# A graph attention layer on TensorE: the residuals one step earlier, adj unconverted, the first softmax ahead of tile 3's split, and the last batch's order

## The chip, the core and the metric

The kernel runs on one core of a Trainium2 chip. The core has five engines that run their own instruction streams side by side and wait for each other by semaphores: TensorE (matrix products, PE in the profile), VectorE (DVE), ScalarE (ACT), GpSimd (POOL) and SyncE (SP), which here only issues DMA transfers. The metric is the device time of one execution in microseconds; lower is better.

## The reference

```python
def _L0_gnn_ref(h, adj, adj_weight, W, a):       # called with h = x, adj_weight = adj
    H, F = (16, 64)
    B, N, D = h.shape                            # 32, 512, 1024
    Wh = jnp.matmul(h, W)
    Wh = Wh.reshape(B, N, H, F).transpose(0, 2, 1, 3)
    Wh1 = jnp.matmul(Wh, a[:, :, :F, :])
    Wh2 = jnp.matmul(Wh, a[:, :, F:, :])
    e = jax.nn.leaky_relu(Wh1 + Wh2, negative_slope=ALPHA)
    mask = (adj == 0)[:, None, :, :]
    att = jnp.where(mask, NEG_INF, e)
    att = jax.nn.softmax(att, axis=-1)
    att = att * adj_weight[:, None, :, :]
    h_prime = jnp.matmul(att, Wh)
    h_prime = h_prime.transpose(0, 2, 1, 3).reshape(B, N, H * F)
    return jax.nn.elu(h_prime)

x = _layernorm(x + _L0_gnn_ref(x, adj, adj, L0_gnn_W, L0_gnn_a), axis=-1)
```

The score e depends on the row alone, so a row's attention weights are one number per head for its neighbours and one for the others. The kernel therefore multiplies adj itself with Wh and scales each row and head afterwards.

## The kernel before, in words

One batch is one graph of 512 nodes: four tiles of 128 nodes (t = 0 to 3). The kernel walks over 32 batches: batch 0 is written out, batches 1 to 30 run in a loop of two batches a turn, batch 31 is written out. In the code `first` and `last` mark the two outer ones.

TensorE computes, tile by tile, Wh = x W in two halves of 512 columns (`product`, lines 279 to 281). Each float32 factor is split into a high and a low part, and three products are summed, so that a half is 8 x 3 = 24 matmuls and a tile 48. After tile 3 comes `aggregate` (lines 316 and 318): adj times Wh in 8 groups of 8 matmuls, in the order of `HP_ORDER` (tile 0 half 0, tile 1 half 0, tile 0 half 1, tile 1 half 1, then tiles 2 and 3). The groups share four PSUM banks `hp_ps0` to `hp_ps3`; group 4 takes the bank of group 0 and waits until that one has been read (`z_ready`). The last product of a tile 3 waits for `wide_count` (line 339), a number from adj that decides at line 345 whether adj needs its low part too; with these data it doesn't, and the branch of line 348 is taken.

ScalarE and VectorE surround this by an order written out by hand, in four steps t = 0 to 3 for each batch:

- `split_xT`: high part of the next tile of x on ScalarE (line 358), low part on VectorE (483).
- adj transposed: VectorE turns it from int32 to float32 (`adjT_to_float`, 488), ScalarE copies the high part (425), VectorE subtracts (`split_adjT`, 492).
- `count_neighbours` (VectorE, 499), the sum of squares of adj (ScalarE, 433), bounds on GpSimd (`row_bounds`).
- Wh: ScalarE copies the high part of each half out of PSUM (439), VectorE computes the low part and the product with a (`split_Wh`, 521 and 525) and then the head sums (`sum_heads`, 530).
- softmax in two groups, tiles 0 to 2 and tile 3: `exponents` and `scales` on VectorE with an exponential on ScalarE (381) between them.
- z: VectorE takes each group out of PSUM and scales it (`scale_rows`, 580).
- ELU, residual and layer norm of the batch before: ScalarE's `below_zero` (362) and `exp_z` (366), VectorE's `add_x` (506) and `residual_sum` (511), ScalarE's `square` (370), GpSimd's `inverse_std`, ScalarE's `normalise` (375). In step t they treat tile t of the batch before.

SyncE issues all loads and stores from one queue, in order, each behind its semaphore waits. No tile of x, adj or z is double buffered by batch: a load waits until the last reader of the tile is done. After the loop, batch 31 has a tail of its own in which the layer norm of tiles 2 and 3 ends on VectorE (660).

## Time and profile before

| | us |
|---|---|
| median of 3 runs (lowest, highest) | 1935.84 (1935.07, 1936.54) |
| the profiled execution | 1936.64 |
| its span, from first to last instruction | 1934.8 |
| TensorE busy | 1879.7 (97%) |
| VectorE busy | 1487.4 (77%) |
| ScalarE busy | 978.0 (51%) |
| GpSimd busy | 275.5 (14%) |

Times in the profile are counted from the start of the span. Matmuls overlap in the array, so TensorE's own speed is read from the distance between the starts of two matmuls, not from their length. A wait is put down to the instruction whose semaphore came last.

### The profile page before, as it was taken

What the parts mean: (1) busy time and instruction counts of PE and PEld (TensorE: products, weight loads), DVE (VectorE), ACT (ScalarE), POOL (GpSimd) and SP (SyncE); (2) the same over time, 40 slices, a digit from 0 to 9 for tenths busy, and PEclk for the clock granted to TensorE, in tenths of its full rate; (3) what the DMA queues carried; (4) which work ended last, traced back from release to release, by engine and by line L of the source; (5) the groups of instructions that cost most, each with busy time, mean ns of one, the idle gap of its engine ahead of it and who ended that gap; (6) DMA issues with size and microseconds to landing.
All of it is one profiled execution on the core that took longest, in us unless ns stands there. A gap on an engine that the chain in (4) does not pass through costs nothing.

```text
span 1934.8 us, 28813 instructions
## 1 busy us (share of the span) xinstructions
PE 1879.7 (97%) x8201; PEld 1536.1 (79%) x8201; DVE 1487.4 (77%) x2873; ACT 978.0 (51%) x1488; POOL 275.5 (14%) x1033
## 2 busy tenths in 40 slices
PE   9999999999999999999999999999999999999995
PEld 7878888888888888888888888888788888888884
DVE  7767777777777777777777777777777777777776
ACT  5445554455544455544455445554445554445545
POOL 0111111111111111111111111111111111111112
PEclk9999999999999999999999999999999999999998
DMA  7333434344443444434353334443344443335322
GB/s 299 112 118 137 168 131 135 125 146 163 136 135 125 152 146 152 146 117 143 136 173 127 134 127 143 163 145 132 120 158 139 154 144 126 134 136 173 136 89 91
DMA packets 99237, 274.01 MB, mean 142 GB/s; under 512 B 15120, under 2 KB 16144, under 8 KB 99088
## 3 DMA queue, kind: packets, MB, share of 16 engines
q1 hardware_dynamic: 99216, 273.74, 41.4%
q8 instruction: 12, 0.20, 0.0%
q14 instruction: 9, 0.07, 0.0%
HBM read 206.57 MB, written 67.11 MB: 141 GB/s over the span
## 4 chain that ended last, share of the span: by engine, by line
DVE 40%; PE 33%; ACT 15%; issue 10%; ACTq 1%; DVEq 0%; DMA 0%; POOL 0%; SPq 0%
PE hp_ps L316 7%; PE hp_ps L318 6%; DVE z L511 6%; PE Wh_ps L281 6%; PE Wh_ps L279 6%; PE Wh_ps L280 6%; ACT z L375 6%; DVE xT_low L483 6%; DVE e_buf L506 6%; DVE Wh_a L525 5%; ACT Wh_high L439 5%; DVE head_sum L530 5%; DVE Wh_low L521 5%; DVE adjT_raw L488 2%; ACT adj_sq L433 2%
## 5 line engine op out<-in xcount | busy, mean ns | idle before, releaser
L279 PE MATMUL Wh_ps<-W_high,xT_high 128*128 128x512 f32 x2000 | 778.1, 389 | 0.0
L280 PE MATMUL Wh_ps<-W_high,xT_low 128*128 128x512 f32 x2000 | 778.0, 389 | 0.0
L281 PE MATMUL Wh_ps<-W_low,xT_high 128*128 128x512 f32 x2000 | 778.0, 389 | 0.0
L279 PEld LDWEIGHTS Wh_ps<-W_high,xT_high 128*128 128x128 f32 x2000 | 375.4, 188 | 78.3 <-DVE xT_low L483 0.3
L280 PEld LDWEIGHTS Wh_ps<-W_high,xT_low 128*128 128x128 f32 x2000 | 375.5, 188 | 78.0
L281 PEld LDWEIGHTS Wh_ps<-W_low,xT_high 128*128 128x128 f32 x2000 | 375.5, 188 | 77.7
L316 PE MATMUL hp_ps<-Wh_high,adjT_high 128*128 128x512 f32 x1024 | 406.4, 397 | 31.6 <-DVE z L580 26.2
L318 PE MATMUL hp_ps<-Wh_low,adjT_high 128*128 128x512 f32 x1024 | 400.6, 391 | 0.0
L425 ACT ACTIVATE adjT_high<-adjT_raw 128x512 fp32r<-128x512 f32 x128 | 81.0, 633 | 597.5 <-DVE adjT_raw L488 597.5
L521 DVE TENSOR_TENSOR Wh_low<-Wh_ps,Wh_high 128x512 fp32r<-128x512 f32 x254 | 175.7, 692 | 229.7 <-ACT Wh_high L439 225.9
L316 PEld LDWEIGHTS hp_ps<-Wh_high,adjT_high 128*128 128x128 f32 x1024 | 193.2, 189 | 92.6 <-DVE z L580 38.5
L580 DVE TENSOR_TENSOR z<-hp_ps,att_scale 128x512 f32<-128x512 f32 x256 | 168.5, 688 | 97.8 <-PE hp_ps L318 91.2
L318 PEld LDWEIGHTS hp_ps<-Wh_low,adjT_high 128*128 128x128 f32 x1024 | 193.3, 189 | 39.5 <-issue 0.7
L439 ACT ACTIVATE Wh_high<-Wh_ps 128x512 fp32r<-128x512 f32 x254 | 147.4, 581 | 71.3 <-PE Wh_ps L281 71.2
L362 ACT ACTIVATE e_buf<-z 128x1024 f32<-128x1024 f32 x126 | 132.9, 1055 | 93.2 <-DVE z L580 93.2
L525 DVE TENSOR_TENSOR Wh_a<-Wh_ps,a_sum 128x512 f32<-128x512 f32 x254 | 172.9, 681 | 0.0
L530 DVE TENSOR_REDUCE head_sum<-Wh_a 128x16 f32<-128x1024 f32 x128 | 156.2, 1220 | 4.4
L710 POOL TENSOR_TENSOR cnt<-nodes,cnt 128x1 f32<-128x1 f32 x128 | 24.5, 192 | 938.5 <-DVE nonzero L499 929.4
L511 DVE SCALAR_TENSOR_TENSOR z<-z,e_buf 128x1024 f32<-128x1024 f32 x126 | 154.3, 1225 | 4.3
L375 ACT ACTIVATE z<-z,shift,rstd 128x1024 f32<-128x1024 f32 x126 | 155.1, 1231 | 1.6 <-POOL shift L727 1.6
L506 DVE SCALAR_TENSOR_TENSOR e_buf<-e_buf,x_row 128x1024 f32<-128x1024 f32 x126 | 153.6, 1219 | 1.7 <-ACT e_buf L366 1.7
L483 DVE TENSOR_TENSOR xT_low<-xT_raw,xT_high 128x1024 fp32r<-128x1024 f32 x125 | 152.0, 1216 | 0.0
(91 smaller groups left out, 1374.7 us busy)
## 6 DMA issues: line engine op xcount, KB each, us to landing
x_row<-in_x SPq DMA_DIRECT2D x128, 512.0 KB, 3.3
out<-z SPq DMA_DIRECT2D x127, 512.0 KB, 2.9
xT_raw<-in_xT SPq DMA_DIRECT2D x126, 512.0 KB, 4.2
adj_row<-in_adj SPq DMA_DIRECT2D x128, 256.0 KB, 3.1
adjT_raw<-in_adjT SPq DMA_DIRECT2D x128, 256.0 KB, 3.5
x_row<-in_W SPq DMA_DIRECT2D x4, 512.0 KB, 8.3
z<-in_W SPq DMA_DIRECT2D x3, 512.0 KB, 6.8
xT_raw<-in_xT SPq DMA_DIRECT2D x8, 128.0 KB, 7.1
```

The source lines that it names most:

```text
L279: nc.tensor.matmul(to, high, W_high[:, k, cols], start=(k == 0), stop=False)
L280: nc.tensor.matmul(to, low, W_high[:, k, cols], start=False, stop=False)
L281: return nc.tensor.matmul(to, high, W_low[:, k, cols], start=False, stop=(k == K - 1))
L316: nc.tensor.matmul(hp_ps[g % 4][:], weights, Wh_high[:, j, cols], start=(j == 0 and part is adjT_high), stop=False)
L318: done = nc.tensor.matmul(hp_ps[g % 4][:], weights, Wh_low[:, j, cols], start=False, stop=(j == T - 1 and part is adj_parts[-1]))
L375: nc.scalar.activation(z[:, t, :], z[:, t, :], ACT.Identity, bias=shift[:, t:t + 1], scale=rstd[:, t:t + 1]).then_inc(norm_ready, 1)
L483: nc.vector.tensor_tensor(low, xT_raw[:, q, :, :], high.bitcast(F32), ALU.subtract).then_inc(xT_low_ready, 1)
L506: nc.vector.scalar_tensor_tensor(place[t], place[t], -1.0, x_row[:, t, :], ALU.add, ALU.add).then_inc(residual_ready, 1)
L511: nc.vector.scalar_tensor_tensor(z[:, t, :], z[:, t, :], 0.0, place[t], ALU.max, ALU.add, accum_out=row_sum[:, t:t + 1]).then_inc(y_ready, 1)
L521: nc.vector.tensor_tensor(Wh_low[:, t, cols], bank, Wh_high[:, t, cols].bitcast(F32), ALU.subtract).then_inc(Wh_low_ready, 1)
L525: nc.vector.tensor_tensor(Wh_a[:, cols], bank, a_sum[:, cols], ALU.mult).then_inc(Wh_a_ready, 1)
L530: nc.vector.tensor_reduce(head_sum[:, t, :], Wh_a[:].rearrange("p (h f) -> p h f", f=F), AX.X, ALU.add).then_inc(head_sum_ready, 1)
```

## The change

- `adjT_raw` is declared as int32; `adjT_to_float` and its semaphore go, ScalarE and VectorE read the integers.
- Counting adj is spread as `COUNTED = [(0, 1), (2,), (3,), ()]` over the steps, instead of two tiles in each of steps 0 and 1. `wide_row` moves from step 1 to step 2, the transfer of `wide_rows` from the head of step 2 to behind its loads.
- The residual of a batch's tile 0 is added while its own aggregation still runs, and tiles 1 to 3 are in steps 0 to 2 of the next batch (before: tile t in step t). ScalarE's ELU passes, squares and normalisations, the loads of x and the stores move with them.
- In step 3, `exponents` and `scales` of tiles 0 to 2 and then `wide_count` stand ahead of both halves of tile 3's split. The head sum of tile 3 stands behind z of group 0, its softmax behind z of group 1. The low part of the next batch's tile 1 is computed ahead of z of group 7.
- In batch 31, tile 1 too is normalised on VectorE, and both engines finish tile by tile.

```diff
+        COUNTED = [(0, 1), (2,), (3,), ()]
...
 # SyncE
                     if not first:
-                        sp.wait_ge(residual_ready, n - T + 1)
-                        load_x(n, t)
-                        if t > 0:
-                            store(n - T - 1, t - 1)
+
+                        for u in {0: (0, 1), 1: (2,), 2: (3,), 3: ()}[t]:
+                            sp.wait_ge(residual_ready, T * (b - 1) + u + 1)
+                            load_x(T * b + u, u)
                     if not last:
-
-                        for u in range(2 * t, min(2 * t + 2, T)):
+                        for u in COUNTED[t]:
...
-                if not first:
-                    store(T * b - 1, T - 1)
+                    if t == 2:
+
+                        sp.wait_ge(wide_ready, b + 1)
+                        sp.dma_start(wide_flat[:], wide_rows[:]).then_inc(wide_moved, 16)
+                    if not first:
+                        store(n - T, t)
...
 # ScalarE
+            def elu_exp(b, m, t, start, place=e_place):
+                act.wait_ge(z_ready, 8 * b + HP_AFTER[t])
+                if not start:
+
+                    act.wait_ge(sq_ready, m - 1)
+                below_zero(m, t, place)
+                exp_z(m, t, place)
...
-                    act.wait_ge(adjT_float, n + 1)
+                    act.wait_ge(adjT_loaded[t], 16 * (b + 1))
...
-                    if not first and t > 0:
-                        normalise(n - T - 1, t - 1)
+                    if t == T - 1:
+                        softmax_exp(b, 0)
...
                         if h == 0 and not first:
-                            square(n - T, t)
-                        if h == 0 and t == T - 1:
-                            softmax_exp(b, 0)
-                if not first:
-                    normalise(T * b - 1, T - 1)
+                            if t < 2:
+                                elu_exp(b - 1, n - T + 2, t + 2, False)
+                            normalise(n - T, t)
+                            if t < T - 1:
+                                square(n - T + 1, t + 1)
+                if not last:
+
+                    act.wait_ge(Wh_done, 2 * (T * b + T))
+                    split_xT(xT_high[:, 1, :, :], 1, 2 * b + 2)
                 softmax_exp(b, 1)
+                for t in range(2):
+                    elu_exp(b, T * b + t, t, first)
...
 # VectorE
-                    if not first:
-                        add_x(b - 1, n - T, t)
-                        residual_sum(n - T, t)
-                    adjT_to_float(b, t)
-                    for u in range(2 * t, min(2 * t + 2, T)):
+                    if not first and t < T - 1:
+                        add_x(b - 1, n - T + 1, t + 1)
+                        residual_sum(n - T + 1, t + 1)
+                    for u in COUNTED[t]:
...
                     if t == T - 1:
+                        exponents(b, 0, first)
+                        scales(b, 0, first)
                         dve.wait_ge(wide_moved, 16 * (b + 1))
...
                     split_Wh(n, t, 0, first)
-                    if t == T - 1:
-                        exponents(b, 0, first)
-                        scales(b, 0, first)
                     split_Wh(n, t, 1, first)
-                    sum_heads(n, t)
+                    if t < T - 1:
+                        sum_heads(n, t)
+                scale_rows(b, 0, first)
+                sum_heads(T * b + T - 1, T - 1)
+                scale_rows(b, 1, first)
                 exponents(b, 1, first)
-                scale_rows(b, 0, first)
-                scale_rows(b, 1, first)
+                scale_rows(b, 2, first)
                 scales(b, 1, first)
-
-                dve.wait_ge(softmax_step, SOFTMAX_STEPS * (2 * b + 2))
-                for g in range(2, 4 if last else 8):
-                    scale_rows(b, g, first)
+                scale_rows(b, 3, first)
+                place = e_place_last if last else e_place
+                add_x(b, T * b, 0, place)
+                scale_rows(b, 4, first)
+                residual_sum(T * b, 0, place)
+                scale_rows(b, 5, first)
+                if not last:
+                    scale_rows(b, 6, first)
+                    split_xT(T * b + T + 1, 1, xT_high[:, 1, :, :], xT_low[:, 1, :, :])
+                    scale_rows(b, 7, first)
...
 # GpSimd
-                    for u in range(2 * t, min(2 * t + 2, T)):
-                        row_bounds(T * b + u, u, first and u == 0)
                     if not first:
                         inverse_std(n - T, t)
+                    for u in COUNTED[t]:
+                        row_bounds(T * b + u, u, first and u == 0)
```

VectorE, step 3 of a batch, shown for batch 0, whose rows hold no register instructions: the stretch from the low part of the next tile of x to the head of the softmax of tiles 0 to 2 (operands of 48 or 3x16 columns), before. `Wh_ps10` and `Wh_ps11` are the PSUM banks of tile 3's two halves.

```order
L483 TENSOR_TENSOR xT_low<-xT_raw,xT_high 128x1024
L488 CAST adjT_raw<-adjT_raw 128x512
L492 TENSOR_TENSOR adjT_low<-adjT_raw,adjT_high 128x512
L638 TENSOR_REDUCE wide_count<-wide_flat 1x1
L521 TENSOR_TENSOR Wh_low<-Wh_ps10,Wh_high 128x512
L525 TENSOR_TENSOR Wh_a<-Wh_ps10,a_sum 128x512
L546 SCALAR_TENSOR_TENSOR e_act<-head_sum 128x48
```

The same engine and step in the changed kernel, directly behind the split of adj's transpose, up to `wide_count`.

```order
L545 SCALAR_TENSOR_TENSOR e_act<-head_sum 128x48
L546 TENSOR_TENSOR row_max<-e_act,bound 128x48
L548 TENSOR_TENSOR row_max<-row_max,bound 128x48
L550 TENSOR_SCALAR expo<-row_max 128x3x16
L551 TENSOR_TENSOR expo<-e_act,row_max 128x3x16
L552 TENSOR_SCALAR expo<-expo 128x96
L560 TENSOR_TENSOR mass<-prob,cnt 128x3x16
L562 TENSOR_TENSOR mass<-prob,cnt 128x3x16
L564 TENSOR_TENSOR denom<-mass 128x48
L566 RECIPROCAL denom<-denom 128x48
L569 TENSOR_TENSOR att_scale<-prob,denom 128x48
L639 TENSOR_REDUCE wide_count<-wide_flat 1x1
```

The cast is gone and eleven softmax instructions now stand ahead of `wide_count`, which stood right behind the split of adj.

VectorE during the aggregation of batch 0, from the split of tile 3's second half (bank `Wh_ps11`) on, before.

```order
L521 TENSOR_TENSOR Wh_low<-Wh_ps11,Wh_high 128x512
L525 TENSOR_TENSOR Wh_a<-Wh_ps11,a_sum 128x512
L530 TENSOR_REDUCE head_sum<-Wh_a 128x16
L546 SCALAR_TENSOR_TENSOR e_act<-head_sum 128x16
L547 TENSOR_TENSOR row_max<-e_act,bound 128x16
L549 TENSOR_TENSOR row_max<-row_max,bound 128x16
L551 TENSOR_SCALAR expo<-row_max 128x16
L552 TENSOR_TENSOR expo<-e_act,row_max 128x16
L553 TENSOR_SCALAR expo<-expo 128x32
L580 TENSOR_TENSOR z<-hp_ps0,att_scale 128x512
L580 TENSOR_TENSOR z<-hp_ps1,att_scale 128x512
```

The same place in the changed kernel.

```order
L520 TENSOR_TENSOR Wh_low<-Wh_ps11,Wh_high 128x512
L524 TENSOR_TENSOR Wh_a<-Wh_ps11,a_sum 128x512
L580 TENSOR_TENSOR z<-hp_ps0,att_scale 128x512
L529 TENSOR_REDUCE head_sum<-Wh_a 128x16
L580 TENSOR_TENSOR z<-hp_ps1,att_scale 128x512
L545 SCALAR_TENSOR_TENSOR e_act<-head_sum 128x16
```

The first z stood behind the head sum and six softmax instructions; it now stands directly behind the split, and the second z behind the head sum.

ScalarE in the tail of batch 31, from the ELU pass of tile 2 (into `Wh_a`) on, before; `a_sum` holds tile 3's halves.

```order
L362 ACTIVATE Wh_a<-z 128x1024
L366 ACTIVATE Wh_a<-Wh_a 128x1024
L375 ACTIVATE z<-z,shift,rstd 128x1024
L370 ACTIVATE e_buf,var<-z,bias 128x1024
L467 ACTIVATE a_sum<-z 128x512
L470 ACTIVATE a_sum<-a_sum 128x512
L375 ACTIVATE z<-z,shift,rstd 128x1024
L467 ACTIVATE a_sum<-z 128x512
```

The same place in the changed kernel.

```order
L362 ACTIVATE Wh_a<-z 128x1024
L366 ACTIVATE Wh_a<-Wh_a 128x1024
L370 ACTIVATE e_buf,var<-z,bias 128x1024
L468 ACTIVATE a_sum<-z 128x512
L471 ACTIVATE a_sum<-a_sum 128x512
L468 ACTIVATE a_sum<-z 128x512
L471 ACTIVATE a_sum<-a_sum 128x512
L375 ACTIVATE z<-z,shift,rstd 128x1024
```

The normalisation that stood between tile 3's two halves is gone from ScalarE, and the other one stands behind both.

## Rows read from the trace of the kernel before

**Rows 1.** Page: engines' busy us and instructions; one group's count, busy, mean ns.

```profile
PE 1879.7 (97%) x8201; PEld 1536.1 (79%) x8201; DVE 1487.4 (77%) x2873; ACT 978.0 (51%) x1488; POOL 275.5 (14%) x1033
...
L439 ACT ACTIVATE Wh_high<-Wh_ps 128x512 fp32r<-128x512 f32 x254 | 147.4, 581 | 71.3 <-PE Wh_ps L281 71.2
```

**Rows 2.** List of waits, whole span: us in total, times, longest.

```profile
PE hp_ps L316 <- DVE z L580: 26.2, 29, 0.9
```

**Rows 3.** Timeline of TensorE, batch 11: start, length, instruction, [idle before].

```profile
710.09 0.39 PE L281 MATMUL Wh_ps<-W_low,xT_high 128*128 128x512 f32 x1
710.41 0.47 PE L316 MATMUL hp_ps<-Wh_high,adjT_high 128*128 128x512 f32 x1
710.73 0.39 PE L318 MATMUL hp_ps<-Wh_low,adjT_high 128*128 128x512 f32 x1
...
717.52 0.39 PE L318 MATMUL hp_ps<-Wh_low,adjT_high 128*128 128x512 f32 x1
718.84 0.50 PE L316 MATMUL hp_ps<-Wh_high,adjT_high 128*128 128x512 f32 x1 [0.92 <-DVE z L580]
719.17 0.39 PE L318 MATMUL hp_ps<-Wh_low,adjT_high 128*128 128x512 f32 x1
```

**Rows 4.** Timeline of VectorE, batch 11, same columns.

```profile
702.26 1.22 DVE L530 TENSOR_REDUCE head_sum<-Wh_a 128x16 f32<-128x1024 f32 x1
703.39 1.22 DVE L483 TENSOR_TENSOR xT_low<-xT_raw,xT_high 128x1024 fp32r<-128x1024 f32 x1
704.52 1.22 DVE L506 SCALAR_TENSOR_TENSOR e_buf<-e_buf,x_row 128x1024 f32<-128x1024 f32 x1
...
707.12 0.42 DVE L488 CAST adjT_raw<-adjT_raw 128x512 f32<-128x512 int32 x1
708.23 0.69 DVE L492 TENSOR_TENSOR adjT_low<-adjT_raw,adjT_high 128x512 fp32r<-128x512 f32 x1 [0.70 <-ACT adjT_high L425]
708.84 0.27 DVE L638 TENSOR_REDUCE wide_count<-wide_flat 1x1 int32<-1x128 f32 x1
...
711.05 0.22 DVE L546 SCALAR_TENSOR_TENSOR e_act<-head_sum 128x48 f32<-128x48 f32 x1
...
714.26 0.69 DVE L521 TENSOR_TENSOR Wh_low<-Wh_ps,Wh_high 128x512 fp32r<-128x512 f32 x1
...
715.58 1.22 DVE L530 TENSOR_REDUCE head_sum<-Wh_a 128x16 f32<-128x1024 f32 x1
...
718.09 1.29 DVE L580 TENSOR_TENSOR z<-hp_ps,att_scale 128x512 f32<-128x512 f32 x2
```

**Rows 5.** DMA issues, whole span: count, KB each, median us to landing.

```profile
wide_flat<-wide_rows SPq DMA_DIRECT2D x32, 0.5 KB, 3.6
```

**Rows 6.** Timeline of TensorE, batch 1.

```profile
109.31 0.39 PE L281 MATMUL Wh_ps<-W_low,xT_high 128*128 128x512 f32 x1
114.38 0.76 PE L316 MATMUL hp_ps<-Wh_high,adjT_high 128*128 128x512 f32 x1 [4.68 <-DVE Wh_low L521]
...
120.40 0.39 PE L316 MATMUL hp_ps<-Wh_high,adjT_high 128*128 128x512 f32 x1
```

**Rows 7.** Page, DMA queues: transfers, MB, share.

```profile
q8 instruction: 12, 0.20, 0.0%
```

**Rows 8.** Timeline of TensorE, its last matmul.

```profile
1913.62 0.39 PE L318 MATMUL hp_ps<-Wh_low,adjT_high 128*128 128x512 f32 x1
```

**Rows 9.** Timeline of VectorE, tail of batch 31.

```profile
1907.85 1.29 DVE L580 TENSOR_TENSOR z<-hp_ps,att_scale 128x512 f32<-128x512 f32 x2
1910.82 1.22 DVE L506 SCALAR_TENSOR_TENSOR e_buf<-e_buf,x_row 128x1024 f32<-128x1024 f32 x1 [1.69 <-ACT e_buf L366]
...
1914.04 1.22 DVE L506 SCALAR_TENSOR_TENSOR e_buf<-e_buf,x_row 128x1024 f32<-128x1024 f32 x1
...
1926.99 0.69 DVE L677 SCALAR_TENSOR_TENSOR a_sum<-a_sum,x_row 128x512 f32<-128x512 f32 x1 [2.53 <-ACT a_sum L470]
...
1931.06 1.00 DVE L660 TENSOR_SCALAR z<-z,minus_mean,rstd 128x512 f32<-128x512 f32 x2 [1.06 <-POOL rstd L722]
```

More of the change, by code:

```diff
@@ L231, in batch @@
                     n = T * b + t
-                    if t == 2:
-                        sp.wait_ge(wide_ready, b + 1)
-                        sp.dma_start(wide_flat[:], wide_rows[:]).then_inc(wide_moved, 16)
                     if (t < T - 2 or not last) and not (first and t < 2):
@@ L252, in batch @@
                         load_adjT(n + T, t)
-                if not first:
-                    store(T * b - 1, T - 1)
+                    if t == 2:
[3 more added lines that the diff above has]
+                        store(n - T, t)
             over_batches(batch)
             m = T * (B - 1)
-            for t in range(2):
-                store(m + t, t)
-            sp.wait_ge(tail_norm_ready, 1)
-            sp.dma_start(out[m + 2, :, :], z[:, 2, :]).then_inc(out_stored[2], 16)
+            store(m, 0)
+            for t in (1, 2):
+                sp.wait_ge(tail_norm_ready, t)
+                sp.dma_start(out[m + t, :, :], z[:, t, :]).then_inc(out_stored[t], 16)
             for h in range(HALVES):
                 cols = slice(h * BANK, (h + 1) * BANK)
-                sp.wait_ge(tail_norm_ready, 2 + h)
+                sp.wait_ge(tail_norm_ready, 3 + h)
                 sp.dma_start(out[m + 3, :, cols], z[:, 3, cols]).then_inc(out_stored[3], 16)
@@ L409, in batch @@
                     n = T * b + t
-                    if not first:
-                        act.wait_ge(z_ready, 8 * (b - 1) + HP_AFTER[t])
-                        if t > 1:
-                            act.wait_ge(sq_ready, n - T - 1)
-                        below_zero(n - T, t)
-                    if not (first and t < 2) and (t < T - 1 or not last):
+                    if t == 0 and not first:
+                        square(n - T, 0)
+                    if t == 1 and not first or t == 2 or t == 3 and not last:
                         act.wait_ge(Wh_done, 2 * n)
                         split_xT(xT_high[:, (t + 1) % 2, :, :], (t + 1) % 2, 2 * b + (t + 1) // 2)
-                    if not first:
-                        exp_z(n - T, t)
-                    act.wait_ge(adjT_float, n + 1)
+                    act.wait_ge(adjT_loaded[t], 16 * (b + 1))
                     if not first:
@@ L453, in _, with last_tile @@
             m = T * b
-            act.wait_ge(sq_ready, m)
-            for t in range(3):
-                act.wait_ge(z_ready, 8 * b + HP_AFTER[t])
-                below_zero(m + t, t, e_place_last)
-                exp_z(m + t, t, e_place_last)
-                if t == 2:
-                    normalise(m, 0)
-                if t > 0:
-                    square(m + t - 1, t - 1, e_place_last)
-            for h in range(HALVES):
+            elu_exp(b, m + 2, 2, True, e_place_last)
+            square(m, 0, e_place_last)
+            def last_tile(h):
                 cols = slice(h * BANK, (h + 1) * BANK)
@@ L471, in _ @@
                     .then_inc(exp_ready, 1)
-                if h == 0:
-                    normalise(m + 1, 1)
-            square(m + 2, 2, e_place_last)
-            square(m + 3, 3, e_place_last)
+            last_tile(0)
+            last_tile(1)
+            normalise(m, 0)
+            for t in range(1, T):
+                square(m + t, t, e_place_last)
         @block.vector
@@ L732, in batch @@
                     n = T * b + t
-                    for u in range(2 * t, min(2 * t + 2, T)):
-                        row_bounds(T * b + u, u, first and u == 0)
                     if not first:
                         inverse_std(n - T, t)
+                    for u in COUNTED[t]:
+                        row_bounds(T * b + u, u, first and u == 0)
             over_batches(batch)
```

39 lines of the change are left out of this document (17 added, 22 removed).

## The prediction, before the result was known

> **What bounds the kernel now.** I read the page first: TensorE is busy 97% of the span, VectorE 77%, ScalarE 51% [rows 1]. So the question is not which engine is slow but where TensorE stands still. The list of waits answers it: in 29 of the 32 batches a matmul of line 316 waits for VectorE's line 580, 26.2 us of idle time in all [rows 2]. The timeline of TensorE shows one such place in batch 11. Matmuls start every (717.52 - 710.73) / 30 = 0.2263 us; between 717.52 and 718.84 nothing starts for 1.32 us, and the next start after that is 0.33 us away [rows 3]. The loss there is (1.32 - 0.23) + (0.33 - 0.23) = 1.19 us, and 29 times that is **34.5 us**. It stands 31 matmuls behind the first matmul of the aggregation (710.41, called A below), so the waiting one begins group 4, which needs the PSUM bank of group 0, and that bank is freed by the first `scale_rows`.
>
> VectorE's timeline says why that one is late [rows 4]. Around A it runs the softmax of tiles 0 to 2 between the two halves of tile 3's split (711.05 to 714.26, 3.21 us), then the second half's split, the head sum (715.58) and tile 3's own softmax, and the first z only at 718.09, though group 0 had ended near A + 0.10 + 8 x 0.2263 + 0.17 = A + 2.1 = 712.5 (0.10 for the slow first step, 0.17 for the tail of the last matmul, whose row shows 0.39). VectorE is not overloaded; it does the wrong thing first.
>
> Two one-time losses matter as well. In batch 1, 15 starts take 120.40 - 109.31 = 11.09 us instead of 3.40: 7.7 us, of which 5 are standstill and the rest matmuls at 0.43 us a start [rows 6]. And after the last matmul (1913.62) 21.2 us pass to the end of the span at 1934.8 [rows 8].
>
> **The change, part by part.** TensorE's program is the same, instruction for instruction.
>
> *Softmax ahead of the split.* In step 3 of a batch VectorE now does: split_xT, split_adjT, softmax of tiles 0 to 2, `wide_count`, both halves of tile 3's split. From A the second half's copy on ScalarE is done at about A + 0.9 (an estimate from its 0.58 us, [rows 1]), VectorE's two instructions take 715.58 - 714.26 = 1.32, so A + 2.2; z of group 0 then runs to A + 2.85 (two z take 1.29). The head sum, tile 3's exponents (718.09 - 715.58 = 2.51 together) and z of group 1 (0.65) follow: group 1 is evacuated by about A + 4.6, group 2 from A + 6.0 to A + 6.65. Tile 3's scales are under 3.21 less the exponents, so at most 2.1; I take 1.3, and z of group 3 ends at A + 8.6. TensorE asks for these at A + 7.3, 9.15, 11.0 and 12.8 (group length 8 x 0.2263 = 1.81). Every one is early by over 4 us. So the 1.19 us goes in all 29 batches: **-34.5**.
>
> *What is late next.* `wide_count` gates the last product of a tile 3, three matmuls ahead of A: it must be there by A - 0.8, with the weight load A - 1.0. The new chain ahead of it, from the head sum of tile 2 (702.26 = A - 8.15): head sum 1.13, split_xT 1.13, split_adjT 0.61, softmax 3.21, `wide_count` 0.27 [rows 4], no residual (704.52 to 707.12 is gone from this step) and no cast with its round trip to ScalarE (707.12 to 708.23). Sum 6.35: A - 1.8, against 709.11 = A - 1.3 before. Spare: 0.8 us. Its price if the cover is gone: whatever exceeds 0.8, in each of 30 batches.
>
> *The cast dropped.* VectorE loses 128 casts that lie in its idle time, so nothing by itself. `split_adjT` now reads int32; no row shows a subtraction with an integer operand. Bounds: 0.69 us as now, or 0.69 plus the cast's 0.42. I take the first; the second eats 0.4 of the 0.8 us above, and still costs nothing. ScalarE's copy no longer waits for VectorE.
>
> *Residuals a step earlier.* They keep their number and move: tile 0's add and sum lie between z of groups 3 to 5, tile 1's behind z of group 7, and so on. Between A + 8.6 and the last group's end (A + 14.8) VectorE has 6.2 us for four z (2.6), one residual (2.6) and split_xT (1.1): 6.3, with the last z ending near A + 15.4. Nobody waits for that z before group 3 of the next aggregation; tile 1's residual and the counts then fit ahead of the next first half, A + 14.5 + 5.4 = A + 19.9. ScalarE, half idle, takes two passes more in the first half of steps 0 and 1; if its PSUM copy slips, TensorE asks for that bank only two tiles later. On the SyncE queue, x of tiles 0 and 1 loads at step 0, a whole batch ahead of use, and each store goes out one step earlier; the next z of that tile is 30 us off. The transfer of `wide_rows` moves from the head of step 2 to behind that step's loads. It needs 3.6 us [rows 5]; at the latest it starts just ahead of tile 2's split, near A - 11, lands at A - 7, and is read after the softmax at A - 2: hidden. On GpSimd the normalisation moves ahead of the bounds; tile 2's count is taken at step 1, its bounds are read at step 3.
>
> *Batch 1.* The standstill ends at 114.38, and the page puts it down to line 521 [rows 6]; but group 0 needs only the first half's split, and in batch 11 TensorE began it at 710.41, 3.9 us ahead of the second half's split at 714.26 [rows 3, 4]. The instruction queue has 12 transfers in the whole run [rows 7]; I take it that code for the branch of line 348 was loaded. TensorE's code is unchanged, so I keep the 7.7 us. The Trainium skill ("Runtime: NRT & Kernel Launch", section "Instruction fetch mechanics") says that a taken branch whose target is outside the engine's window must first fetch it by DMA; by that rule the stall stays, which is the forecast's side, whereas by the releaser named in the row it would go. The trace shows that such transfers are few, not whose code they carry.
>
> *Tail.* Last A is 1913.62 - 63 x 0.2263 = 1899.4, so the tail from A is 35.4 us. Now: the first add follows z of group 2 by 1910.82 - 1907.85 = 2.97, A + 9.0. One add, one residual and one z take 1914.04 - 1910.82 = 3.22; three of these and one z more (0.65) end at A + 19.3, with the small means A + 19.4. The half tiles: the first about 1.4 (two instructions of 0.69), the second with all that follows up to the last normalise 1931.06 - 1926.99 = 4.07, and 0.5 that I allow, by choice, for one more GpSimd chain ahead of it: A + 25.4. From there to the end 1934.8 - 1931.06 = 3.74: A + 29.2 [rows 8, 9]. Saved: **6.3**, because the second half no longer waits 2.53 us for ScalarE and the residuals no longer bunch up behind group 7. Bounds: 0, if the three stores that now leave together or GpSimd's chain eat it; 8, if GpSimd adds nothing and the adds overlap better.
>
> **Sum.** The profiled execution took 1936.64 us, 1.84 more than its span, and 0.8 more than the median of the three (1935.84). 1936.64 - 34.5 - 6.3 = 1895.8 for it; 1895.0 against the median.
>
> **Rivals.**
> 1. *As forecast*, 1895, own range 1891 to 1899. Chance 0.74.
> 2. *Batch 1's stall goes too*, because it did hang on the second half's split, which the change brings forward: 1895 - 7.7 = 1887. For it: the row's releaser, and the coincidence of the times. Against: the same place in batch 11. Chance 0.07. The rule of the Trainium skill named above speaks against it.
> 3. *The tail gives nothing*: 1901. For it: one normalise and one store more on the last chain. Against: the 2.53 us wait and its order. Chance 0.08.
> 4. *The wait moves to `wide_count`*: the chain is later than A - 1.0. For it: only 0.8 us spare, and a round trip to ScalarE for the exponential is now on it. Against: each step is from a row, and it comes out earlier than before. At 1.3 us over by the estimate it costs 0.5 x 30 = 15: 1910. Chance 0.06.
> 5. *Slower*: SyncE's queue is in order. The load of the next batch's tile 0 stands behind the store of tile 1, which waits for ScalarE's normalise and GpSimd. ScalarE splits that tile ahead of the copy of adj and of the exponential, so a late load delays the exponential and `wide_count`. From 41 / 30 + 0.8 = 2.2 us of delay the kernel is no faster than now, at 2.4 slower by over 0.2%; at 3 us it is 1895 + 30 x 2.2 = 1961. For it: the queue order. Against: ScalarE is idle half the time, and that load has two tiles' time (22 us). Chance 0.03.
> 6. *The z stall survives*, at another group, and only the tail gains: 1929.5. Against: over 4 us spare at each. Chance 0.02.
>
> **Range and chances.** 1 to 3 hold 0.89; they span 1887 to 1903 with the upper bound of rival 3 and of the first's own range. 0.2% is 3.9 us, about what a measurement of this kernel can tell from no change. Faster by more than that: 1, 2, 3, 4 and 6, 0.97 in all, of which I take off 0.02 for a case 4 so large that nothing is left; slower: 5, 0.03.
>
> **What would show it.** Right: in the waits, TensorE's line 316 no longer waits for the z line in the loop; in batch 11 the 64 starts of the aggregation follow each other at 0.23 us, and two first matmuls of aggregations are 58.1 us apart (256 x 0.2263 and 0.2 at the start) instead of 59.3; z of group 0 starts near A + 2.2 and `wide_count` ends near A - 1.8; batch 1 still loses 7 to 8 us; the last matmul is followed by 14 to 16 us instead of 21.2. Wrong: a new wait of line 279 for `wide_count`, a z line among TensorE's waits, a `split_adjT` of 1.1 us, or stores that end far behind the last normalise.

## The result and the profile after

The changed kernel takes 1886.84 us (median of 4 runs, 1883.49 to 1888.56) against 1936.0 in the same session: 0.9744 of the time before (95% interval 0.9728 to 0.9761). The forecast was 1895 with a range from 1887 to 1903, so the kernel came out 8.2 us faster than forecast, just past the fast end. It also landed on the 1887 of the forecast's rival 2, but not by that rival's mechanism: batch 1 still loses 6.1 us of the 7.7 that rival 2 wanted gone. The profiled execution took 1887.61 us with a span of 1885.8, 49.0 us less than before.

The page shows TensorE busy 99% of the span where it was 97% [rows 1], and the chain that ended last is now nearly all TensorE:

```profile
PE 1866.1 (99%) x8201; PEld 1542.3 (82%) x8201; DVE 1426.2 (76%) x2748; ACT 1000.5 (53%) x1487; POOL 300.6 (16%) x1033
...
PE 98%; ACT 0%; POOL 0%; DVE 0%; DMA 0%; issue 0%; DVEq 0%; SPq 0%
```

In the list of waits (us in total, times, longest) line 316 waits for z no more [rows 2]; what is left of it is one wait, in batch 1:

```profile
PE hp_ps L316 <- issue: 3.0, 1, 3.0
```

TensorE's timeline (start, length, instruction, idle before) shows batch 1, then batch 11's start of the aggregation, the start of its group 4, and the last matmul:

```profile
109.37 0.39 PE L281 MATMUL Wh_ps<-W_low,xT_high 128*128 128x512 f32 x1
112.79 0.77 PE L316 MATMUL hp_ps<-Wh_high,adjT_high 128*128 128x512 f32 x1 [3.03 <-issue]
113.35 0.63 PE L318 MATMUL hp_ps<-Wh_low,adjT_high 128*128 128x512 f32 x1
...
118.90 0.43 PE L316 MATMUL hp_ps<-Wh_high,adjT_high 128*128 128x512 f32 x1
...
695.82 0.39 PE L281 MATMUL Wh_ps<-W_low,xT_high 128*128 128x512 f32 x1
696.04 0.39 PE L316 MATMUL hp_ps<-Wh_high,adjT_high 128*128 128x512 f32 x1
...
703.07 0.39 PE L318 MATMUL hp_ps<-Wh_low,adjT_high 128*128 128x512 f32 x1
703.30 0.39 PE L316 MATMUL hp_ps<-Wh_high,adjT_high 128*128 128x512 f32 x1
...
1870.86 0.39 PE L318 MATMUL hp_ps<-Wh_low,adjT_high 128*128 128x512 f32 x1
```

Two things differ from [rows 3]. Group 4 begins 0.23 us after group 3 (703.07 to 703.30): the stall is gone. And so is a smaller loss that the forecast kept: the first matmul of the aggregation now follows the last product by 0.22 us (695.82 to 696.04), where it took 0.32 and the next start 0.32 again. VectorE's timeline of the same batch and of the tail says what came earlier:

```profile
689.59 0.68 DVE L491 TENSOR_TENSOR adjT_low<-adjT_raw,adjT_high 128x512 fp32r<-128x512 int32 x1
...
693.38 0.27 DVE L639 TENSOR_REDUCE wide_count<-wide_flat 1x1 int32<-1x128 f32 x1
...
698.08 0.68 DVE L580 TENSOR_TENSOR z<-hp_ps,att_scale 128x512 f32<-128x512 f32 x1
...
703.50 0.69 DVE L580 TENSOR_TENSOR z<-hp_ps,att_scale 128x512 f32<-128x512 f32 x1 [0.25 <-PE hp_ps L318]
...
1876.50 0.69 DVE L687 SCALAR_TENSOR_TENSOR a_sum<-a_sum,x_row 128x512 f32<-128x512 f32 x1
...
1882.00 1.00 DVE L672 TENSOR_SCALAR z<-z,minus_mean,rstd 128x512 f32<-128x512 f32 x2 [0.84 <-POOL rstd L732]
```

With A = 696.04, `wide_count` ends at A - 2.4 (before: A - 1.3), z of group 0 starts at A + 2.0 and z of group 3 at A + 7.5.

The first matmuls of the 32 aggregations cut both spans into comparable pieces (a period is the time from one to the next):

| piece | before, us | after, us | gained |
|---|---|---|---|
| start of the span to batch 0's aggregation | 50.83 | 51.57 | -0.74 |
| batch 0's to batch 1's | 63.55 | 61.22 | 2.33 |
| batch 1's to batch 2's | 61.18 | 61.02 | 0.16 |
| batch 2's to batch 31's, 29 periods | 1723.75 | 1682.77 | 40.98 |
| batch 31's to the end | 35.49 | 29.22 | 6.27 |

A period of the loop is now 58.03 us, which is 256 matmuls of 0.2267 us and nothing else.

### The profile page after: what moved, and what is told of

Read it like the earlier page. It is cut to its first block, busy times and chain, and to the rows that moved or that the text cites. A ratio compares the mean times of both kernels' runs of the same rounds, so it can differ in the third digit from the quotient of the medians.

```text
span 1885.8 us, 28643 instructions
## 1 busy us (share of the span) xinstructions
PE 1866.1 (99%) x8201; PEld 1542.3 (82%) x8201; DVE 1426.2 (76%) x2748; ACT 1000.5 (53%) x1487; POOL 300.6 (16%) x1033
## 4 chain that ended last, share of the span: by engine, by line
PE 98%; ACT 0%; POOL 0%; DVE 0%; DMA 0%; issue 0%; DVEq 0%; SPq 0%
PE Wh_ps L281 24%; PE Wh_ps L279 24%; PE Wh_ps L280 24%; PE hp_ps L316 12%; PE hp_ps L318 12%; PE Wh_ps L293 0%; PE Wh_ps L296 0%; PE Wh_ps L299 0%; DMA z<-in_W 0%; PE hp_ps L281 0%; PE hp_ps L280 0%; PE hp_ps L279 0%; POOL rstd L732 0%; ACT e_buf L370 0%; DVE z L580 0%
## 5 line engine op out<-in xcount | busy, mean ns | idle before, releaser
L441 ACT ACTIVATE Wh_high<-Wh_ps 128x512 fp32r<-128x512 f32 x254 | 151.2, 596 | 485.7 <-PE Wh_ps L281 484.2
L316 PE MATMUL hp_ps<-Wh_high,adjT_high 128*128 128x512 f32 x1024 | 400.2, 391 | 3.0 <-issue 3.0
L580 DVE TENSOR_TENSOR z<-hp_ps,att_scale 128x512 f32<-128x512 f32 x256 | 176.4, 689 | 35.2 <-PE hp_ps L318 31.4
L730 POOL TENSOR_TENSOR rstd<-var,eps 128x1 f32<-128x1 f32 x128 | 24.2, 189 | 964.3 <-ACT e_buf L370 964.3
L370 ACT ACTIVATE e_buf<-z,bias 128x1024 f32<-128x1024 f32 x126 | 143.5, 1139 | 36.6 <-DVE bias L513 36.6
L381 ACT ACTIVATE prob<-expo 128x96 f32<-128x96 f32 x64 | 16.5, 258 | 259.3 <-DVE expo L552 259.3
```

What stands on the lines that cost most here:

```text
L316: nc.tensor.matmul(hp_ps[g % 4][:], weights, Wh_high[:, j, cols], start=(j == 0 and part is adjT_high), stop=False)
L580: nc.vector.tensor_tensor(z[:, t, h * BANK:(h + 1) * BANK].rearrange("p (a f) -> p a f", f=F), hp_ps[g % 4][:].rearrange("p (a f) -> p a f ...
```

## The experiments

The runs ask where the 8.2 us beyond the forecast came from. **Theory A**: the branch of TensorE after the products reads `wide_count`, and a count that lands shortly ahead of the branch delays the aggregation although no wait for it is listed; the 0.2 us at each start, which the forecast took for a fixed cost, is that delay, and the changed kernel's earlier count removed it. Rivals: the 0.2 us belongs to the branch itself, or comes from TensorE's clock or another part of the change. Times are medians; a ratio is to the kernel before in the same session.

**1. `z_order`.** The kernel before with only the z steps rearranged:

```diff
-                    sum_heads(n, t)
-                exponents(b, 1, first)
+                    if t < T - 1:
+                        sum_heads(n, t)
                 scale_rows(b, 0, first)
+                sum_heads(T * b + T - 1, T - 1)
                 scale_rows(b, 1, first)
+                exponents(b, 1, first)
+                scale_rows(b, 2, first)
                 scales(b, 1, first)
...
-                for g in range(2, 4 if last else 8):
+                for g in range(3, 4 if last else 8):
```

> The kernel before, with one part of the change: on VectorE z of group 0 stands directly behind tile 3's split, the head sum behind it, z of group 1, tile 3's exponents, z of group 2, its scales, z of groups 3 to 7. Nothing else is touched. Theory 1 (the z wait was VectorE's order at this place alone): z of group 0 can start about 2.5 us earlier, group 4 finds its bank free, the wait of 1.19 us goes in 29 batches, about 1901. Rival (the residual and the cast in step 3 made VectorE late, and only their move frees it): z stays late, 1925 to 1936. In both the slow start of each aggregation (0.3 us at each of its first two steps, 0.23 in the changed kernel) stays as before.

Measured: 1899.74 us, 0.9815 (0.9798 to 0.9831). TensorE's waits list no z. In batch 11, TensorE's timeline keeps the late start and has no gap at group 4 (707.03):

```profile
699.37 0.39 PE L281 MATMUL Wh_ps<-W_low,xT_high 128*128 128x512 f32 x1
699.70 0.47 PE L316 MATMUL hp_ps<-Wh_high,adjT_high 128*128 128x512 f32 x1
700.00 0.39 PE L318 MATMUL hp_ps<-Wh_low,adjT_high 128*128 128x512 f32 x1
...
707.03 0.39 PE L316 MATMUL hp_ps<-Wh_high,adjT_high 128*128 128x512 f32 x1
```

The mean period of batches 2 to 30 falls from 59.44 to 58.22, that is 1.23 us for the z stall (1.19 forecast). The remaining 0.19 over 58.03 is the late start.

**2. `z_order_wide_first`.** The same, and the count read at the head of step 3, ahead of the residual:

```diff
+                    if t == T - 1:
+                        dve.wait_ge(wide_moved, 16 * (b + 1))
+                        nc.vector.tensor_reduce(wide_count[:], ...)
                     if not first:
                         add_x(b - 1, n - T, t)
```

> The run above with one more edit: in step 3 wide_count is computed ahead of the residual, some 5 us earlier, while the split of adj's transpose ends where it did. Theory A (TensorE's branch waits for wide_count, and the 0.2 us lost at each aggregation's start is that number coming late): the starts go to 0.23 us, about 5.5 us less than the run above, near 1896. Theory B (the branch waits for the split of adj's transpose) or theory C (the branch itself costs it): no difference to the run above, near 1901.

Measured: 1891.3 us, 0.9771 (0.9755 to 0.9788), 8.4 less than experiment 1. The starts of the steady batches are at 0.22 to 0.23 us. The gain in their 29 periods is 3.8 us (1688.23 to 1684.43) and not the 5.5 of the starts, because some 1.6 us go to small pauses from the aggregation's 23rd matmul on, where TensorE's list of waits names the split of tile 3 (line 521), 16 times. The larger part of the 9.4 us between the two profiles, 5.7, comes from batch 1: its gap is 2.87 instead of 5.06, and in TensorE's timeline no slow stretch follows:

```profile
108.96 0.39 PE L281 MATMUL Wh_ps<-W_low,xT_high 128*128 128x512 f32 x1
111.83 0.47 PE L316 MATMUL hp_ps<-Wh_high,adjT_high 128*128 128x512 f32 x1 [2.49 <-issue]
112.14 0.40 PE L318 MATMUL hp_ps<-Wh_low,adjT_high 128*128 128x512 f32 x1
112.37 0.39 PE L316 MATMUL hp_ps<-Wh_high,adjT_high 128*128 128x512 f32 x1
```

**3. `no_branch_after`.** The changed kernel without the branch:

```diff
-                wide = pe.value_load(wide_count[0:1, 0:1], min_val=0, max_val=N)
                 pe.wait_ge(adjT_low_ready, T * b + T)
-                with pe.If(wide > 0):
-                    aggregate(b, first, (adjT_high, adjT_low))
-                with pe.Else():
-                    aggregate(b, first, (adjT_high,))
+                aggregate(b, first, (adjT_high,))
```

> The changed kernel without TensorE's read of wide_count and without its branch: adj's low part is left out always, as these data would have it anyway. Theory 1 (the standstill in batch 1 is code that the branch has to load): it goes, with the slow matmuls behind it, 1887 less 6 is 1881, and single runs scatter by less than the 5 us of the changed kernel. Rival (it hangs on work of VectorE or ScalarE in batch 1): it stays, 1887.

Measured: 1880.15 us (1880.01 to 1880.42), 0.9713 (0.9697 to 0.973). Every period, batch 1's too, is 58.02 or 58.03. So batch 1's whole loss belongs to the branch. Of the page's DMA queues, the instruction queue now has 8 transfers where it had 12 [rows 7]:

```profile
q8 instruction: 8, 0.13, 0.0%
```

**4. `cast_kept`.** The changed kernel with the cast of adj back on VectorE:

```diff
-                    act.wait_ge(adjT_loaded[t], 16 * (b + 1))
+                    act.wait_ge(adjT_float, n + 1)
...
+            def adjT_to_float(b, t):
+                dve.wait_ge(adjT_loaded[t], 16 * (b + 1))
+                nc.vector.tensor_copy(adjT_raw[:, t, :], ...).then_inc(adjT_float, 1)
...
+                    adjT_to_float(b, t)
                     for u in COUNTED[t]:
```

> The changed kernel with the cast of adj put back on VectorE, ahead of the counts of each step; ScalarE's copy of adj waits for it again. The forecast gave the cast no price of its own. In step 3 it puts about 1.1 us into the chain ahead of wide_count, which then comes at about A - 1.3 instead of A - 2.4. Theory A (wide_count gates the branch): the slow start comes back, 0.2 us in each of 30 batches, about 1893. Theories B and C: 1887, since the split of adj's transpose still ends at A - 4.7. If the z wait came back as well it would be over 1900.

Measured: 1993.38 us, 1.0301 (1.0284 to 1.0318), 106 us above the changed kernel; both theories missed. The list of waits has rival 4 of the forecast:

```profile
ACT adjT_high L428 <- DVE adjT_raw L492: 636.5, 128, 5.7
...
PE Wh_ps L280 <- DVE wide_count L645: 53.5, 32, 1.8
```

Three timelines of one batch give the way there. ScalarE's, with the copies of adj and of tile 2's Wh:

```profile
657.69 0.63 ACT L428 ACTIVATE adjT_high<-adjT_raw 128x512 fp32r<-128x512 f32 x1 [5.72 <-DVE adjT_raw L492]
...
661.58 0.58 ACT L442 ACTIVATE Wh_high<-Wh_ps 128x512 fp32r<-128x512 f32 x1
```

VectorE's, from the split of that copy to the count:

```profile
662.20 0.69 DVE L525 TENSOR_TENSOR Wh_low<-Wh_ps,Wh_high 128x512 fp32r<-128x512 f32 x1 [1.46 <-ACT Wh_high L442]
...
666.91 0.69 DVE L496 TENSOR_TENSOR adjT_low<-adjT_raw,adjT_high 128x512 fp32r<-128x512 f32 x1 [0.70 <-ACT adjT_high L428]
...
670.59 0.28 DVE L645 TENSOR_REDUCE wide_count<-wide_flat 1x1 int32<-1x128 f32 x1
```

TensorE's, at the last product and the start of the aggregation:

```profile
668.77 0.39 PE L282 MATMUL Wh_ps<-W_low,xT_high 128*128 128x512 f32 x1
670.92 0.50 PE L280 MATMUL Wh_ps<-W_high,xT_high 128*128 128x512 f32 x1 [1.76 <-DVE wide_count L645]
...
672.18 0.66 PE L317 MATMUL hp_ps<-Wh_high,adjT_high 128*128 128x512 f32 x1 [0.30 <-issue]
672.64 0.63 PE L319 MATMUL hp_ps<-Wh_low,adjT_high 128*128 128x512 f32 x1
```

In step 2 the cast stands behind the residual, and ScalarE's queue stops for it for 5.7 us. ScalarE's copies of tile 2's Wh, VectorE's split of them and step 3 all move back, step 3 has the cast and its round trip (0.42 and 0.70) on top, and the softmax comes before the count. The count lands 1.9 us after the moment at which TensorE could have gone on.

That wait is not all of the 106 us. In about every second batch TensorE's clock falls behind the wait and the late start: matmuls start 0.43 us apart instead of 0.23, and the view by windows (stretch, its length, then busy us and count of each engine, PEclk, which is the granted clock as a share of full speed, and DMA share and rate) shows half the clock, the lower of its two levels (1.2 of 2.4 GHz):

```profile
672.30:675.60 3.30, 3.30 (x8) 2.59 (x9) 1.29 (x2) 1.16 (x2) 0.00 (x0) 0.50 0.71 247
```

Of the 97 us that the 29 steady periods are longer, the distances between matmul starts put some 57 on the wait for the count, 15 on the late start and 23 on these slow stretches.

**5. `wide_late`.** The changed kernel with the count behind the first half of tile 3's split:

```diff
                         scales(b, 0, first)
+                    split_Wh(n, t, 0, first)
+                    if t == T - 1:
                         dve.wait_ge(wide_moved, 16 * (b + 1))
                         nc.vector.tensor_reduce(wide_count[:], ...)
-                    split_Wh(n, t, 0, first)
```

> The changed kernel with one line moved: VectorE reads the wide count only after its split of the first half of tile 3's product, some 1.3 us later in its order (0.69 for the split and its gap, plus the wait for ScalarE's copy if there is one), so at about A-1.1 instead of A-2.4, which is where it stands in the kernel before (A-1.3). Theory A (TensorE's branch comes late when the count lands less than some 2 us ahead of the aggregation): a gap of 0.30 to 0.35 returns at the start of every aggregation in place of 0.22 to 0.23, and part of batch 1's 1.9 us and batch 0's 0.5; that is 5 to 9 us in all, 1892 to 1896. Rival B (the gain of 6.5 beyond the forecast came from elsewhere, such as the residual's new place or TensorE's clock): the time stays at 1887, the gaps at 0.23.

Measured: 1905.0 us, 0.9839 (0.9825 to 0.9852). The direction is theory A's, the 18 us are two to more than three times its size. In VectorE's timeline of batch 11 the count ends at 700.90:

```profile
700.64 0.26 DVE L641 TENSOR_REDUCE wide_count<-wide_flat 1x1 int32<-1x128 f32 x1
```

TensorE's timeline of the same place:

```profile
701.77 0.39 PE L281 MATMUL Wh_ps<-W_low,xT_high 128*128 128x512 f32 x1
702.56 0.47 PE L316 MATMUL hp_ps<-Wh_high,adjT_high 128*128 128x512 f32 x1 [0.40 <-issue]
702.87 0.40 PE L318 MATMUL hp_ps<-Wh_low,adjT_high 128*128 128x512 f32 x1
```

The aggregation could have started at 702.00 and starts at 702.56; the second matmul is 0.08 late on top.

**6. `old_softmax_order`.** The changed kernel with the softmax, its exponential and the z steps as before; residuals early and no cast:

```diff
-                        exponents(b, 0, first)
-                        scales(b, 0, first)
                         dve.wait_ge(wide_moved, 16 * (b + 1))
                         nc.vector.tensor_reduce(wide_count[:], ...)
                     split_Wh(n, t, 0, first)
+                    if t == T - 1:
+                        exponents(b, 0, first)
+                        scales(b, 0, first)
                     split_Wh(n, t, 1, first)
...
+                exponents(b, 1, first)
                 scale_rows(b, 0, first)
```

> The changed kernel with one part undone: the first softmax group, its exponential on ScalarE and the z steps go back to the order of before, while the residuals stay one step forward and the cast stays out. The wide count then stands ahead of tile 3's split again, about 3.4 us earlier. If the softmax's new place is what frees the z steps, the wait of TensorE for z comes back, at about 1.19 us in each of 29 batches: 1920 or so. If the residual's move out of step 3 and the missing cast are already enough (the last add of the residual and its sum, some 2.5 us, no longer stand ahead of tile 3's split, and the wait was 1.2), no wait for z is seen and the time is 1885 to 1890. I take the second at 0.6.

Measured: 1882.29 us (1881.54 to 1882.87), 0.9722 (0.9709 to 0.9735), and no wait for z. With A = 689.69 VectorE's first z starts at A + 4.65, where TensorE needs its bank at A + 7.3:

```profile
694.34 1.29 DVE L580 TENSOR_TENSOR z<-hp_ps,att_scale 128x512 f32<-128x512 f32 x2
```

So the z stall has two sufficient cures in this diff, this one and experiment 1's, and the softmax's new place is needed for neither.

**7. `swap_branch`.** The changed kernel with the branch turned round:

```diff
-                with pe.If(wide > 0):
-                    aggregate(b, first, (adjT_high, adjT_low))
-                with pe.Else():
+                with pe.If(wide < 1):
                     aggregate(b, first, (adjT_high,))
+                with pe.Else():
+                    aggregate(b, first, (adjT_high, adjT_low))
```

> The changed kernel with its TensorE branch turned round: the test is for a count below 1 and the aggregation without adj's low part is written first, the one with it behind. The computation is the same. If batch 1's stall of 3.4 us and the half-clock stretch behind it (some 3 more) come of jumping forward over the long unused body, they go or shrink: 1880 to 1883, as without any branch (1880.2). If they come of the branch being there at all (TensorE stops at it until its way is known, and then fetches), the time stays at 1884 to 1888.

Measured: 1880.54 us (1880.4 to 1881.87), 0.9715 (0.9701 to 0.9728). Batch 1 has no stall and no slow stretch; TensorE's timeline there:

```profile
108.42 0.39 PE L281 MATMUL Wh_ps<-W_low,xT_high 128*128 128x512 f32 x1
108.64 0.39 PE L316 MATMUL hp_ps<-Wh_high,adjT_high 128*128 128x512 f32 x1
108.87 0.39 PE L318 MATMUL hp_ps<-Wh_low,adjT_high 128*128 128x512 f32 x1
```

What cost 6 us was that the body that runs stood behind the one that does not, not the branch as such. The number of instruction transfers stays 12.

**8. `wide_first_after`.** The changed kernel with the count ahead of the softmax:

```diff
-                        exponents(b, 0, first)
-                        scales(b, 0, first)
                         dve.wait_ge(wide_moved, 16 * (b + 1))
                         nc.vector.tensor_reduce(wide_count[:], ...)
+                        exponents(b, 0, first)
+                        scales(b, 0, first)
```

> The changed kernel with the wide count ahead of the first softmax group instead of behind it, so some 3.4 us earlier, at about A-5.8. By theory A the steady batches have nothing left to gain (0.23 already); batch 1's stall, which was 3.4 with a half-clock stretch behind it here and 2.9 without one in the version of before that reads the count early, may lose up to 4: 1883 to 1887. If the count lands before the row's way through DRAM is done, VectorE waits for it ahead of the softmax and the time rises: 1890 or more.

Measured: 1881.03 us (1880.96 to 1881.6), 0.9715 (0.9702 to 0.9729), faster than expected. The steady periods are 58.03 as in the changed kernel. Of the 6.0 us between the two profiles 5.3 are at batch 1 and 0.7 in the start of the span. Batch 1's gap in TensorE's timeline is 1.00, and no slow stretch follows:

```profile
108.68 0.39 PE L281 MATMUL Wh_ps<-W_low,xT_high 128*128 128x512 f32 x1
109.68 0.47 PE L316 MATMUL hp_ps<-Wh_high,adjT_high 128*128 128x512 f32 x1 [0.61 <-issue]
```

**9. `swap_wide_late`.** The edits of experiments 5 and 7 together.

> The changed kernel with both edits: the wide count behind the first half of tile 3's split (alone it cost 18 us: 1905.0) and the branch turned round (alone it gave 1880.5). Theory A (the count's lateness delays the branch whichever way it is written): the aggregations still start 0.4 to 0.6 us late, so 1892 to 1899, less only batch 1's part. Rival J (what is late is the jump forward over the unused body): no gap at the starts, 1880 to 1882.

Measured: 1894.47 us, 0.9782 (0.9769 to 0.9796). The aggregations still start late, so the delay by the count is apart from the jump; the turned branch makes it smaller, by 0.15 us on average. TensorE's timeline of batch 11:

```profile
693.31 0.39 PE L281 MATMUL Wh_ps<-W_low,xT_high 128*128 128x512 f32 x1
693.97 0.47 PE L316 MATMUL hp_ps<-Wh_high,adjT_high 128*128 128x512 f32 x1 [0.27 <-issue]
```

**10. `cast_kept_wide_first`.** Experiment 4's cast with experiment 8's order.

> The changed kernel with the cast of adj back on VectorE (1993.4 alone) and the wide count read ahead of the first softmax group. If the cast costs what it does because the chain of cast, ScalarE's copy, split and softmax ends in the wide count, then the count, some 3.1 us earlier, lands about 1.9 us ahead of the undelayed aggregation: no wait of TensorE for the count, starts late by 0.1 to 0.4 at most, 1882 to 1896. If the cast harms elsewhere (Wh's copies late for TensorE's PSUM banks, the transfers of adj), much of the 106 us stays: over 1930.

Measured: 1906.39 us, 0.9847 (0.9832 to 0.9862), between the two expectations. The wait for the count is gone, 87 of the 106 us with it, and so are the slow stretches of the clock in the loop. But the period is 58.73, and TensorE's waits and timeline name the next link of the same late chain, the split of tile 3's first half, which stands behind the softmax. The row of the waits:

```profile
PE hp_ps L317 <- DVE Wh_low L525: 11.7, 29, 0.4
```

The timeline of one batch, where the seventh matmul of the aggregation is 0.56 late:

```profile
700.68 0.39 PE L319 MATMUL hp_ps<-Wh_low,adjT_high 128*128 128x512 f32 x1
701.47 0.50 PE L317 MATMUL hp_ps<-Wh_high,adjT_high 128*128 128x512 f32 x1 [0.40 <-DVE Wh_low L525]
```

**The count's lead against the start's delay.** The lead is from the count's end to the time at which the aggregation could start (0.23 us after the last product); means over the steady batches.

| kernel | lead, us | delay of the first matmul, us |
|---|---|---|
| cast_kept | 0.85 | 0.45 |
| swap_wide_late | 1.16 | 0.34 |
| wide_late | 1.17 | 0.49 |
| before | 1.20 | 0.11 |
| z_order | 1.20 | 0.09 |
| cast_kept_wide_first | 1.90 | 0.00 |
| changed kernel | 2.46 | 0.00 |
| z_order_wide_first | 5.52 | 0.00 |

Theory A holds: the delay is there at leads up to 1.2 us and gone from 1.9 on. The lead alone does not set its size: at nearly the same lead it is 0.1 in the kernel before and 0.5 in `wide_late`.

The records of TensorE's sequencer, the part that loads registers and branches, give the rest. These are the loads of the count into a register in the steady batches, for the kernel before and then for `wide_late` (line, number of loads, ns as least/median/most, first and last start in us):

```profile
L343 PEldq TENSOR_LOAD <-wide_count x25: 298/302/304, 352.5 to 1779.2; - x25
L343 PEldq TENSOR_LOAD <-wide_count x25: 643/657/687, 349.2 to 1756.0; - x25
```

In the kernel before, the load begins 0.06 us after the count's end and takes 0.30; then 0.45 pass to the branch, 0.22 in it (line 345) and 0.27 more to the first matmul. That is a way of 1.30 us, and what the lead does not cover of it is the delay: 0.1 at a lead of 1.20, 0.45 at the 0.85 of `cast_kept`. In `wide_late` and `swap_wide_late` the load takes 0.66, and in the latter the turned branch only 0.07, so their ways are 1.66 and 1.51, again lead and delay together. Why the load takes twice as long in these two is open. TensorE's clock is not the cause: around the late start of batch 11 in the kernel before (700 to 717) the granted clock is 1.00.

In batch 1 the branch instruction itself is long. Its records for the kernel before and the changed one:

```profile
L345 PEldq COMPARE_BRANCH  x1: 4938/4938/4938, 109.2 to 109.2; - x1
L345 PEldq COMPARE_BRANCH  x1: 4278/4278/4278, 108.2 to 108.2; - x1
```

It takes 3.5 to 5.2 us there in all nine kernels that keep its two bodies in the old order, and the first matmul follows 0.26 us after its end. In batch 2 it takes 0.3 to 0.4, in the middle of the loop 0.22, and in batch 1 of experiment 7 0.08. One transfer of the instruction queue q8 falls into each of the nine long branches, and between 190 and 1800 us that queue has none in any run. Why their length varies is open.

## Why the prediction missed, step by step

The sum was 34.5 + 6.3 = 40.8 us; 49.0 came.

- **The z stall, -34.5.** The mechanism was right, and the term was low by 1.1: experiment 1 gives 1.226 us a period, 35.6 in 29. The other half of the claim, that the softmax's new place cures it, was more than was needed (experiment 6).
- **The failed step: "256 x 0.2263 and 0.2 at the start".** The prediction saw the late start in [rows 3], took its 0.10 as "the slow first step" and kept it as a constant. It is the branch waiting for a count that had just landed. The same paragraph that worked out the count's new time, A - 1.8, set its deadline by the last product alone ("it must be there by A - 0.8, with the weight load A - 1.0"), left out the way from the count over the register and the branch to the first matmul, 1.30 us, and so gave an earlier count no gain. Moving the count in experiments 2, 5 and 9 moves the delay. The price is 0.19 us in 29 periods, 5.5 us, and with the 1.1 above it makes, to 0.1, the 6.5 that the loop gained beyond the forecast (40.98 - 34.5).
- **Batch 1's 7.7 us kept.** It became 6.1 (118.90 - 109.37 - 3.40), and a 0.7 us pause in batch 0's aggregation went as well: 2.5 us that the forecast did not have. Placing it on the branch's code and not on line 521, which the row named, was right: it goes with the branch (experiment 3) and with the jump (experiment 7). That it would not move was wrong: its gap falls from 5.1 to 3.4 and to 1.0 as the count's lead in batch 1 goes from 1.2 to 2.2 and to 5.6 (before, changed, experiment 8). The branch instruction lasts 4.9, 4.3 and 3.8 us there, and the earlier it begins, the more of it is hidden. The lead is not all of it: in experiment 2 the lead is 5.5 and the gap 2.87, as the branch also waits for the split of adj's transpose (line 344) and begins only 1.2 us before the aggregation could. The Trainium skill ("Runtime: NRT & Kernel Launch", section "Instruction fetch mechanics") says that a taken branch to a target outside the window must fetch first, while code that is run on in sequence is prefetched; experiment 7 agrees, with 0 us of stall when the body that runs stands first, though with 12 transfers as before. Which code each transfer carries no run shows.
- **The count as the next limit, 0.8 us to spare.** It came out better than forecast (A - 2.4 against A - 1.8), and experiment 4 shows how near the edge the order is.
- **The cast, priced at nothing.** The reason given, that the cast lies in VectorE's idle time, misled. In experiment 4 it ended in a wait of ScalarE's queue, and then in a late count and a slower clock. In the new order it would cost 106 us, or 25 with the count early (experiments 4 and 10, each against its twin without the cast). The softmax ahead of the split is affordable only because the cast is gone. What the cast cost in the order before was not run.
- **`split_adjT` on int32**: 0.68 us, the bound that was taken. **The tail**: A + 29.2 forecast, 29.22 measured, with no wait of 2.53 us ahead of the second half's add [rows 9]. That the sum fits so closely is in part luck: with the last A at 1856.58, the first half tile's add begins at A + 18.6 and not A + 19.4, and from there to the last normalise 6.8 us pass, where 6.0 were allowed. **Slower by SyncE's queue**: no such wait in the list.
- The start of the span lost 0.74 us, which no part of the change explains; it lies between 50.3 and 51.6 in all profiles but that of `cast_kept`, whose first aggregation is delayed too.

Three variants beat the changed kernel: the branch turned round (1880.5), the count ahead of the softmax (1881.0), and the old softmax order (1882.3). The first is within 0.4 us of the kernel without a branch, and each of its 31 periods is TensorE's 256 matmuls.

## What to carry to other kernels

A small gap that recurs at the same place in every turn is a wait until shown otherwise: ask which value the engine reads there, and move its producer by a microsecond to see. When a branch depends on a value from another engine, give the value a lead over the branch as well as over the listed wait, and write the body that usually runs first. An operation in an engine's idle time is free only if no other engine's queue stands still for its result.

## What the hardware showed that was not expected

- A branch of TensorE on a loaded count delays the matmul behind it by 0.1 to 0.5 us when the count lands 0.9 to 1.2 us ahead, and by nothing from 1.9 us on. The way from the count over the register load and the branch to the matmul takes 1.30 us, or 1.66 where the load takes 0.66 instead of 0.30. The list of waits puts the delay down to "issue", or nowhere.
- The order of the two bodies of a branch is worth 6.3 us here (1886.84 to 1880.54). By the profiles 6.2 us lie in the first turn of the loop, in whose first batch the branch takes 4.28 us instead of 0.08.
- After the 3.4 us gap in batch 1, matmuls start 0.43 us apart instead of 0.23; after gaps of 2.87 in experiment 2 and 3.39 in experiment 10 none do, so the length of the gap alone is not shown to decide it. The stretch costs 3.0 us (61.02 - 58.03), nearly as much as the gap itself. The view by windows of the changed kernel, with the granted clock as in experiment 4, shows the lower of TensorE's two levels, 1.2 of 2.4 GHz, and then the full one:

```profile
112.80:118.40 5.60, 5.60 (x13) 4.42 (x14) 1.82 (x2) 0.00 (x0) 0.00 (x0) 0.50 0.01 3
119.50:125.00 5.50, 5.50 (x26) 4.56 (x25) 4.39 (x15) 3.06 (x4) 0.00 (x0) 1.00 0.00 0
```
